# Mixture-of-experts routing in portions of three and four, its sum written to PSUM, the experts from slot 15 to 24, and the expert biases' product behind the third expert

## The chip, the cores and the metric

The kernel runs on one core of a Trainium2 chip. The metric is the device time of one execution in microseconds (us), lower being better. Five engines matter: PE (TensorE, matrix products into PSUM), DVE (VectorE), ACT (ScalarE), POOL (GpSimd) and SP, which issues the DMAs. They run side by side, each through its own list in order, and wait for each other by semaphores.

## The reference

The input is eight images of 128 channels by 64 x 64 pixels, and two layers are applied. What the change touches is the mixture of experts of layer 0, cut here to its core:

```python
x = x + L0_conv(ln_c(x))                  # 3x3 window attention, 8 heads, window outputs normed and summed
t = ln_t(tokens(x))
p = softmax(t @ router_w + router_b)      # 8 experts
top_p, top_i = top_k(p, 2)
top_p = top_p / sum(top_p)
x = x + sum_k top_p[k] * (t @ expert_w[top_i[k]] + expert_b[top_i[k]])
x = x + conv_along_channels(ln_c(x))      # 20 steps folded into one 128x128 matrix
# then: wx = ln_t(x) @ W.T, batch norm over all tokens,
# y_t = sigmoid(wx_t + y_{t-1} @ V.T) over 4096 pixels, x = x + y
```

All eight experts are computed for every pixel; the gates of the six that were not chosen are zero.

## The kernel before

**Chunks and rounds.** A chunk is eight rows of an image, 512 pixels. The 64 chunks go through a software pipeline, written as `rounds`. A round works on three chunks at once: `main` for chunk i (the attention's weighted values, windows, projection), `back` for chunk i - 1 (expert layer, convolution, projection for the recurrence) and `front` for chunk i + 1 (layer norm, q, k, v, score products). A `Fori` loop runs the same body for most of them. After the last round comes the recurrence, 4096 steps one after another, which the change does not touch.

**Slots.** Each engine runs over the same numbered slots s = 0 to 46 of a round and emits what belongs to it there, so the order of each engine's list is written out by hand. Slots 0 to 24 ("MIX") hold the 25 offsets of the 5 x 5 neighbourhood: in slot o PE spreads the attention weights of offset o + 3 into PSUM (`e_spread`, L722), and DVE multiplies those of offset o with the values (`ev`, or `win` for the middle row, both L1328). In the slots 8 to 14 PE writes each spread twice. Slots 26 and 27 start the sums over rows (`row_sums`: L1206, L1209; L1213 follows in slot 28), slots 28 to 36 ("NORM") the windows.

**POOL** adds the products of four of the five rows of offsets (`column_sums`, L507 to L519, five additions a row) as they become ready, raises variances to the power -1/2 for the norms in between (L485), and then, once L1213 is done, makes twelve score products for the next chunk (`products`, L497), which PE reduces (L644).

**Expert layer, back chunk.** DVE picks the two experts from the router's logits in eleven parts (`route`, twenty small instructions on 4 x 8 numbers a partition, each waiting for the one before it; `ROUTE_SLOTS` says which part stands in which slot). Part 7 adds 1 to the exponential that ACT took (L1266), part 8 takes the reciprocal (L1269), part 10 makes the gates (L1278) and the gates times the norm's scale, `gate_rs` (L1280). In slot `G_TURN` PE spreads the gate of expert 0 (L557, `gate_rs`) and turns all gates over (L557, `gate`) once ACT has copied them in slot `G_COPY`; ACT then copies the turned gates as `gT`. In the slots `XG` each expert e takes its turn: DVE scales the centred pixels by the spread gate (`xg`, L1297), PE spreads the gate of expert e + 1 into the same bank, and multiplies by the expert's weights (L771), all eight adding up in one PSUM bank. The product of gates and expert biases (L770) opened that sum. DVE adds the result to the pixels in slot 27 (`xa`, L1300).

**The front chunk** shares these slots: the norm's last product on DVE in slot 13 (L1079), k on PE in 14 (L615), q in 16 (L619), v in 25 (L624).

**Names.** `x` in slot 1 (L1286, one a round) is used below as the mark of a round.

Of the kernel before, what the change touches and what calls it, by code (L numbers as in the profile page):

```python
# [62 lines left out]
def program(nc, x_halo, valid, w_qkvT, w_projT, b_proj, ln1_g, ln1_b, ln2_g, ln2_b, router_w, router_b,  # L63
# [4 lines left out]
    with ExitStack() as ctx:  # L68
# [162 lines left out]
        X1 = 1  # L231

        A_SLOTS, B_SLOTS, C_SLOTS = (1, 2, 5, 7, 8, 8), (28, 29, 30, 31, 33, 34), (36, 36, 38, 39, 42, 43)
        LOGIT, G_COPY, G_TURN = 5, 14, 15
        ROUTE_SLOTS = [9 + part // 2 for part in range(11)]
        XG = [16, 17, 18, 19, 20, 21, 22, 23]
        AHEAD = 3
        VARY = [(0, 4), (4, 8), (8, WINS)]
        XA, XB, STATS = 27, 35, 45
# [315 lines left out]
        def _(pe):  # L555
# [186 lines left out]
            def back_pe(s, i, main):  # L742

                ln_pe("lnA", A_SLOTS, s, x1, "x1_ready", i)
                if s == LOGIT:
                    pe.wait_ge(S["lnA_cent"], i + 1)
                    pe.wait_ge(S["wx_ready"], i)
                    for t in range(TILES):
                        m = pe.matmul(psL[:, t, :], xc[:, P * t:P * t + P], rw[:], start=True, stop=True)
                    m.then_inc(S["logit_mm"], 1)  # L750
                if s in [G_TURN] + XG[:-1]:
                    e = ([G_TURN] + XG).index(s)
                    if e:
                        pe.wait_ge(S["xg_ready"], i * EXPERTS + e)
                    else:
                        pe.wait_ge(S["gs_ready"], i + 1)
                    for t in range(TILES):
                        m = turn(psA[:, 0, P * t:P * t + P], gate_rs[:, t, e:e + 1].to_broadcast([P, P]), ident[:])
                    m.then_inc(S["g_spread"], 1)
                if s == G_TURN:  # L760
                    pe.wait_ge(S["g_ready"], i + 1)
                    for t in range(TILES):
                        m = turn(psA[0:EXPERTS, 1, P * t:P * t + P], gate[:, t, :], ident[:])
                    m.then_inc(S["g_turned"], 1)
                if s in XG:
                    e = XG.index(s)
                    pe.wait_ge(S["xg_ready"], i * EXPERTS + e + 1)
                    if e == 0:
                        pe.wait_ge(S["gT_ready"], i + 1)
                        pe.matmul(psA[:, 1, :], eb[:], gT[:], start=True, stop=False)  # L770
                    pe.matmul(psA[:, 1, :], ew[:, e, :], xg[:, e % 2, :], start=False, stop=e == EXPERTS - 1)\  # L771
                        .then_inc(S["moe_mm"], 1)
                ln_pe("lnB", B_SLOTS, s, xa, "xa_ready", i)
                if s == B_SLOTS[5]:
                    pe.wait_ge(S["lnB_xn"], i + 1)
                    pe.matmul(psA[:, 1, :], conv_mT[:], xn[:], start=True, stop=True).then_inc(S["conv_mm"], 1)
                ln_pe("lnC", C_SLOTS, s, xb, "xb_ready", i)
                if s == C_SLOTS[5]:
                    pe.wait_ge(S["lnC_xn"], i + 1)
                    if main:  # L780
                        pe.wait_ge(S["rcT_ready"], i + 2)
                    pe.matmul(psA[:, 1, :], w_in[:], xn[:], start=True, stop=True).then_inc(S["wx_mm"], 1)

            def round_pe(i, main, front, back):
                j, m = i - 1, i + 1
                for s in range(END):
                    if main and MIX <= s < MIX + OFFS:
                        o = s - MIX
                        if o == 0:
                            pe.wait_ge(S["x1_ready"], i)  # L790
                        else:
                            pe.wait_ge(S["ev_ready"], i * OFFS + o)
                        if o + AHEAD == 4 * NB:
                            pe.wait_ge(S["eT_ready"], 4 * i + 3)
                        if o + AHEAD < OFFS:
                            e_spread(o + AHEAD, 2 if 8 <= o < G_TURN else 1)
                    if NORM <= s < NORM + WINS:
                        n = s - NORM
                        if main:
                            if n == 0:  # L800
                                pe.wait_ge(S["eT_ready"], 4 * i + 4)
                                r_spread(i, 0, 2)
                            if n + 1 < WINS:
                                r_spread(i, n + 1, 3 if n < 6 else 1)
                            pe.wait_ge(S["win_ready"], i * WINS + n + 1)
                            if n:
                                pe.wait_ge(S["sqy_ready"], i * WINS + n)
                            pe.matmul(psY, wproj[:], win[:, n // KW, n % KW, :], start=True, stop=True).then_inc(S["proj_mm"], 1)  # L808
                            if n in (4, 8):
                                var_y(i, n - 1)  # L810
                            if n == 5:
                                turn_var(i, 0)
                        if front:
                            reduce_scores(m, GROUPS[n])
                    if s == SOFT:
                        if main:
                            rs_spread(i, 0, front)
                            rs_spread(i, 1, front)
                            turn_var(i, 1)
                            rs_spread(i, 2, front)  # L820
                            var_y(i, WINS - 1)
                        if front:
                            turn_scores(m)
                    if SUM <= s < SUM + WINS:
                        n = s - SUM
                        if main:
                            if n == 0:
                                pe.wait_ge(S["vary_ready"], 3 * i + 3)
                            pe.wait_ge(S["u_ready"], i * WINS + n + 1)
                            if n + 3 < WINS:  # L830
                                rs_spread(i, n + 3, front)
                        if front and n == WINS - 2:

                            pe.wait_ge(S["eT_ready"], 4 * m + 2)
                            e_spread(0, 1)
                            e_spread(1, 1)
                        if front and n == WINS - 1:
                            e_spread(2, 1)
                        if main:
                            mm = pe.matmul(psF, wproj_g[:], win[:, n // KW, n % KW, :], start=n == 0, stop=n == WINS - 1)  # L840
                            if n == WINS - 1:
                                mm.then_inc(S["final_mm"], 1)
                            if n == 2:

                                pe.wait_ge(S["rc_ready"], i + 1)
                                pe.wait_ge(S["cnt_ready"], i + 1)
                                if back:
                                    pe.wait_ge(S["xb_ready"], j + 1)
                                for t in range(TILES):
                                    mm = turn(psA[0:2, 1, P * t:P * t + P], rc[:, t, :], ident[:])  # L850
                                mm.then_inc(S["rc_turned"], 1)
                            if n == 4:
                                pe.wait_ge(S["rcT_ready"], i + 1)
                                pe.matmul(psF, brow[:], rcT[:], start=False, stop=False)
                        if front and n == 3:
                            turn_e(m, 0)
                        if front and n == 5:
                            turn_e(m, 1)
                        if front and n == 8:
                            turn_r(m)  # L860
                    if back:
                        back_pe(s, j, main)
                    if front:
                        front_pe(s, m)
# [155 lines left out]
        def _(ve):  # L1020
# [200 lines left out]
            def route(i, part):  # L1221
# [40 lines left out]
                if part == 7:  # L1262
                    ve.wait_ge(S["route_step"], k + 11)
                    ve.tensor_tensor(psH, psM, per_tile(top[:, 4, :]), ALU.is_equal).then_inc(S["route_step"], 1)
                    ve.wait_ge(S["exp_ready"], i + 1)
                    ve.tensor_scalar(top[:, 5, :], top[:, 3, :], 1.0, None, ALU.add).then_inc(S["route_step"], 1)  # L1266
                if part == 8:
                    ve.wait_ge(S["route_step"], k + 13)
                    ve.reciprocal(psI[:, :, 0], top[:, 5, :]).then_inc(S["route_step"], 1)  # L1269
                    ve.wait_ge(S["route_step"], k + 14)  # L1270
                    ve.tensor_tensor(top[:, 6, :], top[:, 3, :], psI[:, :, 0], ALU.mult).then_inc(S["route_step"], 1)
                if part == 9:
# [175 lines left out]
```

## Time and profile before

| what | value |
|---|---|
| median of 3 runs | 8147.86 us (8146.34 to 8149.38) |
| profiled execution, its own time | 8154.06 us |
| its span | 8152.3 us |
| busy: PE, DVE, ACT, POOL | 7205.1, 4814.8, 2340.4, 3632.9 us |
| granted TensorE clock, mean | 0.976 of full |
| DMA | 128.85 MB, 16 GB/s |

The span is what the profiler saw of the engines; the execution's own time lies 1.76 us above it. An engine's share of busy time is a mean over two unlike parts: DVE and POOL are busy in the 64 rounds and nearly idle in the recurrence behind them. What an edit in the rounds is worth must be read inside a round, from what each engine waits for there.

### The profile page before, as it was taken

The numbers are of one execution on the slowest core, as the hardware profiler recorded it, in microseconds if no ns is written. First come the engines' busy times: TensorE is split into PE (matmuls) and PEld (weight loads), VectorE is DVE, ScalarE is ACT, GpSimd is POOL, SyncE is SP. The second block draws the span as 40 slices with busy tenths as digits, with TensorE's granted clock in tenths as the row PEclk, the third lists the DMA queues.
The fourth block names the chain that finished last, engine by engine and source line by source line (L and its number), as shares of the span: only waits on it lengthen the run. The fifth ranks groups of instructions, "written<-read, shape, count | busy, mean of one in ns | idle before, by whom it ended". The sixth has DMA issues, their size and how long they took to land.

```text
span 8152.3 us, 170010 instructions
## 1 busy us (share of the span) xinstructions
PE 7205.1 (88%) x61196; PEld 3607.4 (44%) x61901; DVE 4814.8 (59%) x8044; ACT 2340.4 (29%) x6594; POOL 3632.9 (45%) x2669
## 2 busy tenths in 40 slices
PE   6888889888888888888888888888899999999998
PEld 3444444444444444444444444444444444444444
DVE  5878887888788878887888888888600000000000
ACT  1222222222222222222222222222133333333333
POOL 4665666566556655665566566656300000000000
PEclk8999999999999999999999999999899999999999
DMA  0000000000000000000000000000000000000000
GB/s 14 12 12 18 12 12 12 18 12 12 12 17 12 12 16 13 12 12 16 13 12 12 16 13 12 12 16 13 16 18 23 23 23 23 21 23 23 23 23 18
DMA packets 149313, 128.85 MB, mean 16 GB/s; under 512 B 16024, under 2 KB 116512, under 8 KB 149280
## 3 DMA queue, kind: packets, MB, share of 16 engines
q1 hardware_dynamic: 149280, 128.43, 5.1%
q8 instruction: 19, 0.31, 0.0%
q14 instruction: 14, 0.11, 0.0%
HBM read 78.07 MB, written 50.33 MB: 16 GB/s over the span
## 4 chain that ended last, share of the span: by engine, by line
PE 38%; issue 32%; DVE 15%; POOL 10%; DMA 2%; ACT 2%; DVEq 0%; POOLq 0%; SPq 0%; ACTq 0%
PE ps L557 8%; POOL prod_p L497 7%; PE ps L771 4%; PE ps L722 4%; PE ps L840 3%; PE ps L644 3%; PE ps L808 3%; DMA out<-hs 2%; PE ps L563 2%; PE ps L615 2%; POOL rs L485 1%; DVE win L1209 1%; POOL hs L364 1%; PE ps L705 1%; DVE win L1213 1%
## 5 line engine op out<-in xcount | busy, mean ns | idle before, releaser
L497 POOL TENSOR_TENSOR prod_p<-q,k_pad 128x512 f32<-128x512 f32 x768 | 1131.6, 1508 | 484.8 <-DVE win L1213 475.2
L294 DVE TENSOR_SCALAR ps<-hs,tiny 128x256 f32<-128x256 f32 x128 | 93.7, 733 | 2117.8 <-ACT hs L348 2114.1
L336 PE MATMUL ps<-spread,ident_b 128*128 128x512 bf16 x3415 | 1327.6, 390 | 0.2 <-issue 0.2
L328 PE MATMUL ps<-hs,v_rec 128*32 128x8 f32 x32768 | 1017.8, 186 | 211.7 <-ACT hs L348 208.9
L348 ACT ACTIVATE hs<-ps 128x8 f32<-128x8 f32 x4096 | 725.9, 177 | 1521.1 <-PE ps L328 1521.1
L328 PEld LDWEIGHTS ps<-hs,v_rec 128*32 128x32 f32 x32768 | 644.7, 108 | 1115.5 <-ACT hs L348 1115.1
L364 POOL TENSOR_TENSOR hs<-hs 128x256 f32<-128x256 f32 x128 | 109.2, 853 | 2137.2 <-ACT hs L348 2137.2
L1328 DVE TENSOR_TENSOR ev<-ps,v_pad 128x512 f32<-128x512 f32 x1280 | 847.8, 685 | 82.8 <-PE ps L722 78.6
L722 PE MATMUL ps<-eT,spread 120*128 120x512 bf16 x2048 | 644.2, 394 | 150.3 <-DVE win L1328 127.9
L543 POOL TENSOR_TENSOR rsy<-vary,minus_half 128x16 f32<-128x16 f32 (+1 forms) x192 | 433.2, 2268 | 554.9 <-DVE vary L1163 554.9
L695 PE MATMUL ps<-rT,spread 72*128 72x512 bf16 x1408 | 415.3, 392 | 290.3 <-DVE win L1337 290.3
L507 POOL TENSOR_TENSOR hs_a<-ev 128x512 f32<-128x512 f32 x192 | 243.9, 1270 | 871.9 <-DVE ev L1328 871.9
L808 PE MATMUL ps<-win,wproj 128*128 128x512 f32 x1152 | 617.7, 618 | 1.1 <-ACT hs_b L984 0.9
L840 PE MATMUL ps<-win,wproj_g 128*128 128x512 f32 x1152 | 589.0, 593 | 0.0
L485 POOL TENSOR_TENSOR rs<-var,minus_half 128x4 f32<-128x4 f32 (+1 forms) x256 | 373.7, 1460 | 456.4 <-DVE var L1064 395.8
L644 PE MATMUL ps<-prod_d,head_sum 128*32 128x512 f32 x1664 | 550.1, 620 | 3.5 <-DVE prod_d L1093 3.4
L644 PE MATMUL ps<-prod_p,head_sum 128*32 128x512 f32 x1536 | 549.1, 622 | 0.0
L1093 DVE TENSOR_TENSOR prod_d<-ps,k_pad 128x512 f32<-128x512 f32 x832 | 539.2, 679 | 12.5 <-ACT ps L909 11.3
L771 PE MATMUL ps<-xg,ew 128*128 128x512 f32 x1024 | 534.3, 608 | 0.0
L1297 DVE TENSOR_TENSOR xg<-xc,ps 128x512 f32<-128x512 f32 x512 | 351.8, 687 | 280.6 <-PE ps L557 261.3
L336 PEld LDWEIGHTS ps<-spread,ident_b 128*128 128x128 bf16 x4120 | 394.1, 96 | 90.0 <-issue 2.1
L1337 DVE TENSOR_TENSOR win<-win,ps 128x512 f32<-128x512 f32 x576 | 391.1, 679 | 37.0 <-PE ps L695 32.2
(217 smaller groups left out, 11621.5 us busy)
## 6 DMA issues: line engine op xcount, KB each, us to landing
xh<-x_halo SPq DMA_DIRECT2D x64, 384.0 KB, 3.3
xres<-x_halo SPq DMA_DIRECT2D x64, 256.0 KB, 3.4
xb_scratch<-xb SPq DMA_DIRECT2D x64, 256.0 KB, 3.6
wx_scratch<-wx SPq DMA_DIRECT2D x64, 256.0 KB, 2.0
hs<-wx_scratch SPq DMA_DIRECT2D x32, 512.0 KB, 3.9
hs<-xb_scratch SPq DMA_DIRECT2D x32, 512.0 KB, 4.2
out<-hs SPq DMA_DIRECT2D x32, 512.0 KB, 4.9
ok<-valid SPq DMA_DIRECT2D x64, 20.0 KB, 1.7
```

The source lines that it names most:

```text
L328: m = pe.matmul(psZ[32 * g:32 * g + 32, h, IMGS * j:IMGS * (j + 1)], v_rec[:, 32 * g:32 * g + 32], prev, start=False, stop=True, skip_grou ...
L336: pe.matmul(ps[:, 7, :], ident_b[:], spread[:, 0:4, :], start=True, stop=True, skip_group_check=True)
L348: ac.activation(y[:, h, j, :], psZ[:, h, IMGS * j:IMGS * (j + 1)], ACT.Sigmoid).then_inc(S["y_ready"], 1)
L497: pl.tensor_tensor(rows(prod_p[:, n % POOL_RING, :]), rows(q[:]), head_shift(k_pad, SEQ[BY_POOL[n]]), ALU.mult).then_inc(S["prod_pool"], 1)
L557: return pe.matmul(dst, src, idn, start=True, stop=True, is_transpose=True)
L644: pe.matmul(psP[32 * g:32 * g + 32, T, :], head_sum[:, m4, :], src, start=m4 == 0, stop=last)\
L722: m = pe.matmul(psE[:, o % 4, :], spread[0:ge, o % NB, :], eT[:, o // NB, :], start=True, stop=True)
L771: pe.matmul(psA[:, 1, :], ew[:, e, :], xg[:, e % 2, :], start=False, stop=e == EXPERTS - 1)\
L808: pe.matmul(psY, wproj[:], win[:, n // KW, n % KW, :], start=True, stop=True).then_inc(S["proj_mm"], 1)
L840: mm = pe.matmul(psF, wproj_g[:], win[:, n // KW, n % KW, :], start=n == 0, stop=n == WINS - 1)
L1093: ve.tensor_tensor(rows(prod_d[:, n % DVE_RING, :]), rows(psQ), head_shift(k_pad, SEQ[kk]), ALU.mult).then_inc(S["prod_dve"], 1)
L1328: ve.tensor_tensor(rows(ev_row[dy][:, o % NB, :]), rows(psE[:, o % 4, :]), head_shift(v_pad, o), ALU.mult)\
```

## The change

The routing's parts move: three parts each in slots 9 and 10, one in 11, four in 12, in place of two a slot from 9 to 13 and one in 14. The gates are copied in slot 12 (14 before) and turned in slot 13 (15 before). The experts stand in slots 15, 16, 17, 19, 20, 21, 22 and 24 (16 to 23 before). L1266's sum goes to PSUM in place of SBUF. The biases' product no longer opens the experts' sum but is added behind the third expert. The doubled spreads stay in slots 8 to 14, now by a constant.

```diff
-        LOGIT, G_COPY, G_TURN = 5, 14, 15
-        ROUTE_SLOTS = [9 + part // 2 for part in range(11)]
-        XG = [16, 17, 18, 19, 20, 21, 22, 23]
+        BIAS_BEHIND = 2
+        LOGIT, G_COPY, G_TURN = 5, 12, 13
+        ROUTE_SLOTS = [9, 9, 9, 10, 10, 10, 11, 12, 12, 12, 12]
+        XG = [15, 16, 17, 19, 20, 21, 22, 24]
...
                     if e == 0:
                         pe.wait_ge(S["gT_ready"], i + 1)
-                        pe.matmul(psA[:, 1, :], eb[:], gT[:], start=True, stop=False)
-                    pe.matmul(psA[:, 1, :], ew[:, e, :], xg[:, e % 2, :], start=False, stop=e == EXPERTS - 1)\
+                    pe.matmul(psA[:, 1, :], ew[:, e, :], xg[:, e % 2, :], start=e == 0, stop=e == EXPERTS - 1)\
                         .then_inc(S["moe_mm"], 1)
+                    if e == BIAS_BEHIND:
+                        pe.matmul(psA[:, 1, :], eb[:], gT[:], start=False, stop=False)
...
-                            e_spread(o + AHEAD, 2 if 8 <= o < G_TURN else 1)
+                            e_spread(o + AHEAD, 2 if 8 <= o < 15 else 1)
...
-                    ve.tensor_scalar(top[:, 5, :], top[:, 3, :], 1.0, None, ALU.add).then_inc(S["route_step"], 1)
+                    ve.tensor_scalar(psI[:, :, 1], top[:, 3, :], 1.0, None, ALU.add).then_inc(S["route_step"], 1)
...
-                    ve.reciprocal(psI[:, :, 0], top[:, 5, :]).then_inc(S["route_step"], 1)
+                    ve.reciprocal(psI[:, :, 0], psI[:, :, 1]).then_inc(S["route_step"], 1)
```

Line numbers of the changed kernel lie one or two above those of before (L1266 becomes L1268). On DVE, from the end of the routing to the first expert, the list of before reads so, with L1328 the product of one offset and L1079 the front chunk's norm:

```order
L1264 TENSOR_TENSOR ps<-ps,top 128x32
L1266 TENSOR_SCALAR top<-top 128x4
L1328 TENSOR_TENSOR win<-ps,v_pad 128x512
L1269 RECIPROCAL ps<-top 128x4
L1271 TENSOR_TENSOR top<-top,ps 128x4
L1274 TENSOR_TENSOR ps<-ps,top 128x32
L1275 TENSOR_TENSOR hot<-hot,ps 128x32
L1079 TENSOR_TENSOR xc<-xc,ps 128x768
L1328 TENSOR_TENSOR win<-ps,v_pad 128x512
L1278 TENSOR_TENSOR ps<-ps,hot 128x32
L1280 TENSOR_TENSOR gate_rs<-ps,rs 128x32
L1328 TENSOR_TENSOR ev<-ps,v_pad 128x512 x2
```

And the same place on DVE of the changed kernel, where L1330 is the product of an offset and L1081 the norm:

```order
L1266 TENSOR_TENSOR ps<-ps,top 128x32
L1268 TENSOR_SCALAR ps<-top 128x4
L1271 RECIPROCAL ps<-ps 128x4
L1273 TENSOR_TENSOR top<-top,ps 128x4
L1276 TENSOR_TENSOR ps<-ps,top 128x32
L1277 TENSOR_TENSOR hot<-hot,ps 128x32
L1280 TENSOR_TENSOR ps<-ps,hot 128x32
L1282 TENSOR_TENSOR gate_rs<-ps,rs 128x32
L1330 TENSOR_TENSOR win<-ps,v_pad 128x512
L1081 TENSOR_TENSOR xc<-xc,ps 128x768
L1330 TENSOR_TENSOR win<-ps,v_pad 128x512
L1330 TENSOR_TENSOR ev<-ps,v_pad 128x512
```

`gate_rs` is now made two products of offsets and the norm earlier, and the sum's output is `ps`, not `top`. On PE, from slot 12 on, the list of before has k's product (L615) ahead of the gates:

```order
L557 MATMUL ps<-ident,rs 128x128 x6
L722 MATMUL ps<-eT,spread 128x512 x4
L615 MATMUL ps<-xc,wqkv 128x384 x2
L722 MATMUL ps<-eT,spread 128x512
L557 MATMUL ps<-ident,gate_rs 128x128 x4
L557 MATMUL ps<-ident,gate 8x128 x4
L722 MATMUL ps<-eT,spread 128x512
L557 MATMUL ps<-ident,gate_rs 128x128 x4
L770 MATMUL ps<-gT,eb 128x512
L771 MATMUL ps<-xg,ew 128x512
L619 MATMUL ps<-xc,wqkv 128x512
L722 MATMUL ps<-eT,spread 128x512
```

In the changed kernel PE reads so from the same place to the first expert's product (L616 is k's product, L558 a turn, L723 a spread):

```order
L558 MATMUL ps<-ident,rs 128x128 x6
L723 MATMUL ps<-eT,spread 128x512 x2
L558 MATMUL ps<-ident,gate_rs 128x128 x4
L558 MATMUL ps<-ident,gate 8x128 x4
L723 MATMUL ps<-eT,spread 128x512 x2
L616 MATMUL ps<-xc,wqkv 128x384 x2
L723 MATMUL ps<-eT,spread 128x512
L558 MATMUL ps<-ident,gate_rs 128x128 x4
L771 MATMUL ps<-xg,ew 128x512
```

And from there past the third expert, with the biases' product (L774) and q's (L620):

```order
L723 MATMUL ps<-eT,spread 128x512
L558 MATMUL ps<-ident,gate_rs 128x128 x4
L771 MATMUL ps<-xg,ew 128x512
L620 MATMUL ps<-xc,wqkv 128x512
L723 MATMUL ps<-eT,spread 128x512
L558 MATMUL ps<-ident,gate_rs 128x128 x4
L771 MATMUL ps<-xg,ew 128x512
L774 MATMUL ps<-gT,eb 128x512
L723 MATMUL ps<-eT,spread 128x512 x2
```

Both turns of gates now stand ahead of k's product, and the biases' product comes after three experts, next to slot 18, in which no expert stands.

## Rows read from the trace of the kernel before

**Rows 1.** Chain of waits in one round: start us, us, what.

```profile
2129.65 2.50 POOL rs L485
```

**Rows 2.** POOL in time: start, us, engine, line, op, count, idle before.

```profile
2085.94 1.26 POOL L507 TENSOR_TENSOR hs_a<-ev 128x512 f32<-128x512 f32 x1
...
2098.20 1.27 POOL L507 TENSOR_TENSOR hs_a<-ev 128x512 f32<-128x512 f32 x1
...
2103.11 1.26 POOL L519 TENSOR_TENSOR hs<-ev,hs_a 128x512 f32<-128x512 f32 x1
2111.92 1.57 POOL L497 TENSOR_TENSOR prod_p<-q,k_pad 128x512 f32<-128x512 f32 x1 [7.54 <-DVE win L1213]
```

**Rows 3.** DVE in time, the same round, routing to the first row sum.

```profile
2073.98 0.69 DVE L1286 TENSOR_TENSOR x<-xres,ps 128x512 f32<-128x512 f32 x1 [0.96 <-PE ps L840]
...
2081.94 0.16 DVE L1075 TENSOR_SCALAR var<-ps 128x6 f32<-128x6 f32 x1 [0.42 <-PE ps L604]
...
2083.39 0.19 DVE L1245 TENSOR_REDUCE top<-ps 128x4 f32<-128x32 f32 x1
2083.50 0.68 DVE L1328 TENSOR_TENSOR win<-ps,v_pad 128x512 f32<-128x512 f32 x1
...
2086.03 1.19 DVE L1266 TENSOR_SCALAR top<-top 128x4 f32<-128x4 f32 x1
...
2090.24 0.69 DVE L1328 TENSOR_TENSOR ev<-ps,v_pad 128x512 f32<-128x512 f32 x1
...
2096.64 0.69 DVE L1297 TENSOR_TENSOR xg<-xc,ps 128x512 f32<-128x512 f32 x1 [2.33 <-PE ps L557]
...
2105.35 1.75 DVE L1206 TENSOR_TENSOR vs<-hs 128x1536 f32<-128x1536 f32 x1
```

**Rows 4.** DVE in time: the marks of rounds and one more first row sum.

```profile
178.40 0.69 DVE L1286 TENSOR_TENSOR x<-xres,ps 128x512 f32<-128x512 f32 x1 [0.80 <-PE ps L840]
...
357.72 0.69 DVE L1286 TENSOR_TENSOR x<-xres,ps 128x512 f32<-128x512 f32 x1 [0.96 <-PE ps L840]
...
390.70 1.75 DVE L1206 TENSOR_TENSOR vs<-hs 128x1536 f32<-128x1536 f32 x1
...
2163.48 0.69 DVE L1286 TENSOR_TENSOR x<-xres,ps 128x512 f32<-128x512 f32 x1 [0.96 <-PE ps L840]
...
5774.38 0.69 DVE L1286 TENSOR_TENSOR x<-xres,ps 128x512 f32<-128x512 f32 x1 [0.80 <-PE ps L840]
```

**Rows 5.** Stretch table: us; busy PE, PEld, DVE, ACT, POOL; granted clock; DMA, GB/s.

```profile
357.72:390.70 32.98, 29.49 (x138) 16.34 (x136) 25.65 (x56) 6.99 (x11) 26.98 (x22) 0.95 0.00 0
```

**Rows 6.** The line of the sum, L1266: duration ns least/median/largest, all rounds.

```profile
L1266 DVE TENSOR_SCALAR top<-top x64: 158/1194/1201, 191.2 to 5856.6; 128x4 f32<-128x4 f32 x64
```

**Rows 7.** PE in time, the same round, the first experts.

```profile
2092.34 0.65 PE L557 MATMUL ps<-ident,gate_rs 128*128 128x128 f32 x4
2092.91 1.12 PE L770 MATMUL ps<-gT,eb 8*128 8x512 f32 x2
2093.97 1.12 PE L771 MATMUL ps<-xg,ew 128*128 128x512 f32 x2
...
2096.01 0.60 PE L557 MATMUL ps<-ident,gate_rs 128*128 128x128 f32 x4
2096.44 1.02 PE L771 MATMUL ps<-xg,ew 128*128 128x512 f32 x2
2097.30 0.38 PE L722 MATMUL ps<-eT,spread 120*128 120x512 bf16 x1
```

**Rows 8.** DVE's first row sum and POOL's last column sum, first and last chunk.

```profile
118.63 7.68 DVE L1206 TENSOR_TENSOR vs<-hs 128x1536 f32<-128x1536 f32 x1 [2.97 <-POOL hs L519]
...
123.42 1.27 POOL L519 TENSOR_TENSOR hs<-ev,hs_a 128x512 f32<-128x512 f32 x1
...
5801.22 1.28 POOL L519 TENSOR_TENSOR hs<-ev,hs_a 128x512 f32<-128x512 f32 x1
...
5802.26 1.85 DVE L1206 TENSOR_TENSOR vs<-hs 128x1536 f32<-128x1536 f32 x1
```

## The prediction

> **What bounds the kernel now.** I read first the chain of waits inside one round. From the first score product to the norm behind the last it runs on POOL: the twelve products and then L485, which ends at 2129.65 + 2.50 = 2132.15 [rows 1]. Next POOL's own rows: it adds columns without a break until 2103.11 + 1.26 = 2104.37, stands idle for 7.54 us, and starts its first product at 2111.92, released by DVE's L1213 [rows 2]. So what sets a round is when DVE gets through its row sums, and these follow directly on the experts. Then DVE's rows from the mark of the round at 2073.98 to L1206 at 2105.35, 31.37 us [rows 3]. The reader is to see three things there: the sum L1266 takes 1.19 us for four numbers a partition; the third expert waits 2.33 us for PE; and L1206 starts 0.98 us after POOL's last column sum ended.
>
> Rounds are not all alike. From the first mark at 178.40 to the last at 5774.38 are 62 rounds, 90.26 us in the mean [rows 4]. In the round marked 357.72, L1206 starts 32.98 us after the mark in place of 31.37 [rows 3, 4]; the granted clock of that stretch is 0.95 of full [rows 5], a stretch of about 3.3 us at the lower of the two levels (1.2 in place of 2.4 GHz; 0.05 x 2 x 32.98). It costs 1.61 us. The round from 2073.98 to 2163.48 took 89.50 us [rows 3, 4]. If what the mean round takes more lies in this stretch, as in these two, L1206 starts in the mean 31.37 + (90.26 - 89.50) = 32.13 us behind the mark.
>
> **The change, part by part.** I carry times of the round marked 2073.98 forward.
>
> *Routing up to slot 12.* Slot 9 gets two more small instructions. They fit into 0.42 us in which DVE waited for PE before L1075 [rows 3]; no loss. A small instruction lasts 0.19 us (L1245), and one that needs its result starts about then; an unrelated one follows 0.11 us after its start (2083.39 to 2083.50) [rows 3]. Packing four or six in a row loses a few tenths of 0.11 us in each slot, and saves the same where fewer slots have any; I take the sum of that as zero.
>
> *The sum L1266.* Its duration is 1.194 us in the median and 0.158 at the least [rows 6], and in the row shown it ends at 2087.22, within 0.02 us of POOL's L507 (2085.94 + 1.26 = 2087.20) [rows 2, 3]. So it waits for POOL's instruction, and works for 0.16. With its output in PSUM I take 0.16, a gain of 1.03 us for DVE, because small instructions with an operand in PSUM take 0.16 and 0.19 under the same additions of POOL (L1075, L1245) [rows 3]. Were it to wait as before, the gain would be nothing; both ends are kept. The Trainium skill, SBUF — State Buffer, § Who interferes with whom, says that a one-source instruction from SBUF to SBUF can enter a two-port mode and then needs a port pair shared with GpSimd, held by one of the two for a whole instruction; PSUM as output leaves that mode. By that rule the wait goes entirely, a gain of 1.03; by its own row alone it could be anything from 0 to 1.03.
>
> *Gates and k.* Parts 7 to 10 all stand in slot 12. `gate_rs` was done 2090.24 - 0.02 = 2090.22; it now is ahead of the products of slots 13 and 14 and of the norm, so by my count done at 2086.90. PE waits for it in slot 13, with slot 14's spreads and k's product queued behind. Until k can start, the norm L1079 must be done anyway: slot 13's product at 2086.8, the norm at 2087.4, done 2088.4. PE has the two turns (0.43 us each, as 2096.01 to 2096.44 [rows 7]) and two spreads done by 2088.3. So k is not delayed, and cover is 0.1 us. DVE starts slot 15's product at 2088.9 where it was 2090.24 [rows 3], 1.35 us earlier, and expert 0 follows in that slot: scaled by 2090.2, where PE's second spread of a gate began at 2092.34 [rows 7]. That spread now starts at 2090.25, 2.1 us earlier.
>
> *Biases behind the third expert.* L770 takes PE from 2092.91 to 2093.97, 1.06 us, plus 0.13 of gap before it [rows 7]. The product is moved, not removed: PE still does it once. PE bounds this stretch: gate spread 0.43, product 0.86 (2096.44 to 2097.30), one spread 0.22 in each expert's slot. DVE's wait of 2.33 before expert 2 was biases, first product and q together; now q alone and the biases alone fall between experts, beside free slot 18. The total of PE's work is as before, with one spread more behind the first turn (0.22). From the start of the ring to expert 7: it took 2092.34 to L1206 at 2105.35, 13.0 us; it starts at 2090.25 and takes 12.9 to 13.2. DVE is thus ready for L1206 at about 2103.2, 2.15 us earlier.
>
> *Where it stops.* POOL still adds until 2104.37: its chain starts from offset 4's product and is not touched. L1206 has two inputs in SBUF. In the first chunk, where no experts stand in its way, it started at 118.63 and ended at 126.31, 1.62 us after POOL's last addition (123.42 + 1.27 = 124.69). In the last chunk it ended at 5804.11, 1.61 us after POOL's (5802.50) [rows 8]. So it does not get through before POOL stops, and works for 1.61 us then. It will end at 2104.37 + 1.61 = 2105.98 where it ended at 2107.10: 1.12 us a round. The other 1.1 us of DVE's lead are lost in that wait, and they are cover: everything above may be 1.1 us worse with no effect, the sum in SBUF included.
>
> *Lower clock.* In rounds like that marked 357.72 the experts slipped by 1.61 us. POOL's last row of additions starts at 2098.20 and needs slot 19's product, done at 2096.64 + 0.61 + 0.68 = 2097.93 [rows 2, 3]: 0.27 us of cover, so POOL slipped too. Now PE is less idle in slots 12 to 15 and slot 19's product is over 2 us earlier, so a slip of 1.61 no longer reaches POOL. The mean gain is then not 1.12 but 33.88 (32.13 + 1.75) less 32.01 (2105.98 less 2073.98): 1.87 us. Some loss stays in rounds whose lower clock falls on the first slots, ahead of POOL's chain; I allow 0.15.
>
> *Sum.* 62 rounds x 1.72 us = 107 us. From 8154.06, the profiled execution's own time, that gives 8047; this execution lies 6.2 us above the median of the runs, so against the median 8147.86 I predict 8041.
>
> **The rivals.**
>
> 1. *L1206 gets in between two additions of POOL.* For it: L1266 did get in at an addition's end [rows 2, 3]; DVE's arrival at 2103.2 is only 0.1 us behind the start of POOL's last addition, 2103.11. Against it: 7.68 us of waiting through five additions [rows 8]. If it arrives before and is let in, it ends at 2104.8, POOL's last addition at 2106.0, and L1209, which also has two inputs in SBUF, at 2107.6 in place of 2109.4. That is 0.6 us a round more than forecast: 62 x 2.35 = 146, 8002 us. The Trainium skill, same section, has the pair go to whoever starts first, for one whole instruction; read strictly, that is this rival, and the first chunk's row disagrees with it. Chance 0.15.
>
> 2. *The clock does not improve.* Rounds with a lower clock in the stretch stay as frequent and still cost something (in the first slots, where POOL's chain starts, the experts' cover doesn't help). Then only the 1.12 us is gained, 62 x 1.12 = 69, 8079 us; between this and the forecast all values are possible. For it: PE is done with the experts and v some 1.6 us earlier and the windows come only 1.1 us earlier, so its gap between them grows. Against it: its idle time in slots 12 to 15 falls. Chance 0.22.
>
> 3. *No change.* DVE arrives only at 2105.3: the routing saves nothing because the sum still takes 1.19 us and PE's waits for gates cost 1.1 us more than counted. Then 8148 less up to 20. It needs two errors; chance 0.05.
>
> 4. *Slower.* The lower clock falls into the experts' stretch in every round, and twice. Each time costs 1.61 us, so DVE would arrive at 2106.4, L1206 would end at 2108.2, 34.2 us behind the mark against 33.88: 62 x 0.3 = 19 us more, 8167. It decides against the change once the arrival slips by more than 2.8 us (past 2106.1). For it: products of gates with 8 and 128 columns stand closer together. Against it: no round shown lost more than 1.6. Chance 0.04.
>
> **How the numbers follow.** The forecast with gains of 1.4 to 1.9 us a round (8030 to 8061) has 0.54, rival 1 0.15, rival 2 0.22, rivals 3 and 4 0.09. The range from 7998 to 8088 takes in the forecast, most of rival 2 and most of rival 1. Within 0.2% (16 us, about what a measurement of this kernel can tell from no change) lies rival 3; faster has the first three cases.
>
> **What would show it.** After the change: the sum's line at 0.16 us in every round; L1206 (L1208) starting about 1.2 us before POOL's last addition ends and lasting 2.7 to 2.9 us; POOL's idle time before its products 6.4 us in place of 7.54; the wait of 2.33 before the third expert gone, two smaller ones before experts 2 and 3; marks 88.4 us apart in most rounds, where it was 89.5 to 91. I am wrong if L1208 lasts 1.75 us as before, if POOL's additions end at another distance from the mark than 30.4 us, or if marks lie 90 apart.

## The result, and the profile after

| | before | after |
|---|---|---|
| median of 4 runs each, same chip | 8148.62 us (8146.34 to 8152.95) | 8057.28 us (8056.73 to 8058.02) |
| profiled execution, its own time | 8154.06 us | 8057.6 us |
| span | 8152.3 us | 8055.9 us |
| mean granted clock | 0.976 | 0.979 |

The ratio is 0.9887, with a 95% interval of 0.987 to 0.9904. The kernel became 91.3 us faster; 107 us were forecast.

The marks of rounds, DVE in time, answer to [rows 4] (L1288 was L1286):

```profile
177.61 0.69 DVE L1288 TENSOR_TENSOR x<-xres,ps 128x512 f32<-128x512 f32 x1 [0.80 <-PE ps L842]
...
355.78 0.69 DVE L1288 TENSOR_TENSOR x<-xres,ps 128x512 f32<-128x512 f32 x1 [0.96 <-PE ps L842]
...
444.17 0.69 DVE L1288 TENSOR_TENSOR x<-xres,ps 128x512 f32<-128x512 f32 x1 [0.96 <-PE ps L842]
...
533.82 0.69 DVE L1288 TENSOR_TENSOR x<-xres,ps 128x512 f32<-128x512 f32 x1 [0.96 <-PE ps L842]
...
5680.53 0.69 DVE L1288 TENSOR_TENSOR x<-xres,ps 128x512 f32<-128x512 f32 x1 [0.80 <-PE ps L842]
```

The third round (355.78 to 444.17) takes 88.39 us, the fourth 89.65. From the first mark to the last shown lie 62 rounds again, 88.76 us in the mean where it was 90.26 [rows 4]. That is 1.50 us a round or 93 us. It has two parts. The undisturbed round fell from 89.50 to 88.39, which makes 69 us in 62 rounds. What the mean round takes more than the undisturbed one fell from 0.76 to 0.37 us, which makes 24 us.

DVE in the third round, from the routing to the first row sum (L1268 is the sum, L1208 the row sum):

```profile
367.37 0.15 DVE L1268 TENSOR_SCALAR ps<-top 128x4 f32<-128x4 f32 x1
...
368.53 0.19 DVE L1282 TENSOR_TENSOR gate_rs<-ps,rs 128x32 f32<-128x32 f32 x1
...
370.69 0.68 DVE L1330 TENSOR_TENSOR ev<-ps,v_pad 128x512 f32<-128x512 f32 x1
371.29 0.68 DVE L1299 TENSOR_TENSOR xg<-xc,ps 128x512 f32<-128x512 f32 x1
...
374.23 0.69 DVE L1299 TENSOR_TENSOR xg<-xc,ps 128x512 f32<-128x512 f32 x1 [0.23 <-PE ps L558]
...
376.61 0.69 DVE L1299 TENSOR_TENSOR xg<-xc,ps 128x512 f32<-128x512 f32 x1 [0.49 <-PE ps L558]
...
379.49 0.69 DVE L1299 TENSOR_TENSOR xg<-xc,ps 128x512 f32<-128x512 f32 x1 [1.60 <-PE ps L558]
...
384.93 2.88 DVE L1208 TENSOR_TENSOR vs<-hs 128x1536 f32<-128x1536 f32 x1
387.73 0.67 DVE L1302 TENSOR_TENSOR xa<-x,ps 128x512 f32<-128x512 f32 x1
388.33 1.74 DVE L1211 TENSOR_TENSOR win<-hs,vs 128x1536 f32<-128x1536 f32 x1
```

And POOL's last column sum and first product there:

```profile
384.90 1.30 POOL L520 TENSOR_TENSOR hs<-ev,hs_a 128x512 f32<-128x512 f32 x1
392.63 8.27 POOL L498 TENSOR_TENSOR prod_p<-q,k_pad 128x512 f32<-128x512 f32 x6 [6.43 <-DVE win L1215]
```

The wait of 2.33 us before the third expert [rows 3] is now 0.23; before the fourth stands 0.49, behind q's product, and before the fifth 1.60, behind the biases' product. DVE comes to L1208 29.15 us behind the mark (31.37 before, [rows 3]). Until 386.20 POOL still adds; L1208 lasts 2.88 us where it took 1.75 and ends at 387.81, 1.61 us behind POOL. POOL's first product starts 36.85 us behind the mark, where it was 37.94 (2111.92 less 2073.98) [rows 2, 3]. All 64 executions of L1268 take 152 to 156 ns; before, the median was 1194 [rows 6].

The fourth round lost 1.26 us against the third. PE in time there:

```profile
475.71 0.60 PE L696 MATMUL ps<-rT,spread 72*128 72x512 bf16 x2
479.26 1.46 PE L696 MATMUL ps<-rT,spread 72*128 72x512 bf16 x3 [2.95 <-DVE win L1339]
480.51 1.91 PE L810 MATMUL ps<-win,wproj 128*128 128x512 f32 x2
482.22 1.92 PE L564 MATMUL ps<-xa,cent_w 128*128 128x512 f32 x2
```

The same first group in the third round, at the full clock:

```profile
390.85 0.82 PE L696 MATMUL ps<-rT,spread 72*128 72x512 bf16 x3 [2.94 <-DVE win L1339]
```

Stretch table of both places (us; busy PE, PEld, DVE, ACT, POOL; granted clock; DMA, GB/s):

```profile
478.50:485.50 7.00, 6.24 (x11) 2.65 (x12) 4.81 (x7) 0.69 (x1) 4.47 (x4) 0.52 0.00 0
390.00:397.00 7.00, 5.82 (x24) 2.13 (x25) 6.97 (x11) 2.25 (x4) 4.37 (x4) 1.00 0.00 0
```

For 7 us the fourth round has 0.52 of the clock, practically its lower level (1.2 of 2.4 GHz). The clock is down at 478.50 already, within a gap of PE of 2.95 us that ends at 479.26; the three spreads behind it take 1.46 us in place of 0.82. DVE then stands waiting:

```profile
485.44 0.69 DVE L1339 TENSOR_TENSOR win<-win,ps 128x512 f32<-128x512 f32 x1 [2.17 <-PE ps L696]
```

Such a loss falls on 15 of the 62 rounds, nearly every fourth (89.6 to 89.7 us). The very first takes 89.6 as well, with the lower clock at its beginning, 7 us behind the mark; the others take 88.4 to 88.6. 16 times about 1.2 us is 19 us. The gap in front was 2.41 us in the kernel before, PE in time:

```profile
2110.14 0.82 PE L695 MATMUL ps<-rT,spread 72*128 72x512 bf16 x3 [2.41 <-DVE win L1337]
```

### The profile page after: what moved, and what is told of

It is laid out like the page before. It is cut to its first block, busy times and chain, and to the rows that moved or that the text cites. A ratio compares the mean times of both kernels' runs of the same rounds, so it can differ in the third digit from the quotient of the medians.

```text
span 8055.9 us, 169948 instructions
## 1 busy us (share of the span) xinstructions
PE 7151.2 (89%) x61196; PEld 3573.9 (44%) x61901; DVE 4836.7 (60%) x8044; ACT 2340.5 (29%) x6594; POOL 3609.2 (45%) x2669
## 4 chain that ended last, share of the span: by engine, by line
PE 43%; issue 31%; DVE 17%; POOL 5%; DMA 2%; ACT 2%; DVEq 1%; SPq 0%; POOLq 0%; ACTq 0%
PE ps L558 8%; PE ps L771 4%; PE ps L723 4%; PE ps L810 3%; PE ps L842 3%; PE ps L645 3%; POOL prod_p L498 2%; PE ps L696 2%; DVE prod_d L1095 2%; DMA out<-hs 2%; PE ps L564 2%; PE ps L706 2%; DVE win L1211 1%; POOL hs L365 1%; DVE win L1339 1%
## 5 line engine op out<-in xcount | busy, mean ns | idle before, releaser
L498 POOL TENSOR_TENSOR prod_p<-q,k_pad 128x512 f32<-128x512 f32 x768 | 1108.0, 1478 | 413.6 <-DVE win L1215 405.0
L1330 DVE TENSOR_TENSOR ev<-ps,v_pad 128x512 f32<-128x512 f32 x1280 | 841.9, 684 | 83.1 <-PE ps L723 80.1
L723 PE MATMUL ps<-eT,spread 120*128 120x512 bf16 x2048 | 616.3, 383 | 80.3 <-DVE win L1330 64.3
L696 PEld LDWEIGHTS ps<-rT,spread 72*128 72x128 bf16 x1408 | 112.2, 101 | 735.0 <-DVE win L1339 561.4
```

The costliest lines, as they stand in the source:

```text
L498: pl.tensor_tensor(rows(prod_p[:, n % POOL_RING, :]), rows(q[:]), head_shift(k_pad, SEQ[BY_POOL[n]]), ALU.mult).then_inc(S["prod_pool"], 1)
L696: m = pe.matmul(psW, spread[0:gr, n % KW, :], rT[:, n // KW, :], start=True, stop=True)
L723: m = pe.matmul(psE[:, o % 4, :], spread[0:ge, o % NB, :], eT[:, o // NB, :], start=True, stop=True)
L1330: ve.tensor_tensor(rows(ev_row[dy][:, o % NB, :]), rows(psE[:, o % 4, :]), head_shift(v_pad, o), ALU.mult)\
```

## The experiments

The theory: DVE comes to its first row sum earlier, and the round ends up bound by POOL's last column sum, behind which the row sum starts its work (**lock**); what remains of the forecast was lost in the stretch at the lower clock behind PE's gap (**gap**). The rivals: the reordering alone brings it, or the sum alone; the place of the biases' product matters; the row sum could get in between two of POOL's additions.

**e1_sum_only.** Before, with the sum in PSUM alone.

```diff
-                    ve.tensor_scalar(top[:, 5, :], top[:, 3, :], 1.0, None, ALU.add).then_inc(S["route_step"], 1)
+                    ve.tensor_scalar(psI[:, :, 1], top[:, 3, :], 1.0, None, ALU.add).then_inc(S["route_step"], 1)
...
-                    ve.reciprocal(psI[:, :, 0], top[:, 5, :]).then_inc(S["route_step"], 1)
+                    ve.reciprocal(psI[:, :, 0], psI[:, :, 1]).then_inc(S["route_step"], 1)
```

> The kernel before with one edit: the routing's sum goes to PSUM. Theory (POOL's column sums are what stops the gain): DVE reaches the first row sum 1.03 us earlier, so right at the end of POOL's last addition, and a round is 1.0 us shorter; rounds with a lower clock in the experts' stretch keep most of their loss (0.3 to 1.6 us). Together 62 to 85 us faster than before, 8063 to 8086. Rival (the new slots carry the gain, the sum is hidden behind other waits): under 20 us faster, 8128 or more. The sum's line at 0.16 us in each round in either case.

Measured: 8059.95 us beside 8154.55 before on the same chip, ratio 0.9886 [0.987, 0.9903]. The round marked 354.48, DVE and POOL:

```profile
384.81 1.75 DVE L1206 TENSOR_TENSOR vs<-hs 128x1536 f32<-128x1536 f32 x1
```

```profile
383.60 1.28 POOL L519 TENSOR_TENSOR hs<-ev,hs_a 128x512 f32<-128x512 f32 x1
```

L1206 starts 30.33 us behind the mark, 1.04 earlier than before, just as POOL ends its last addition (384.88). The sum alone takes the undisturbed round to 88.47 us, and the mean round to 88.72: 94.6 us off, more than I had expected of it, as what the mean round takes beyond the undisturbed one fell along with it (0.76 to 0.25 us). In the kernel before, the clock falls 16 us behind the mark in 27 of the 62 rounds; here it does so in none. In 16 rounds it falls 7 us behind the mark, for about 7 us, and these rounds take 89.2 to 89.4 us, up to 0.9 more than the undisturbed one.

**e2_order_only.** The changed kernel with the sum in SBUF as before.

```diff
-                    ve.tensor_scalar(psI[:, :, 1], top[:, 3, :], 1.0, None, ALU.add).then_inc(S["route_step"], 1)
+                    ve.tensor_scalar(top[:, 5, :], top[:, 3, :], 1.0, None, ALU.add).then_inc(S["route_step"], 1)
...
-                    ve.reciprocal(psI[:, :, 0], psI[:, :, 1]).then_inc(S["route_step"], 1)
+                    ve.reciprocal(psI[:, :, 0], top[:, 5, :]).then_inc(S["route_step"], 1)
```

> The changed kernel with the routing's sum back in SBUF; slots, experts and biases as changed. Theory: DVE is then up to 1.03 us later, but had 1.2 us of cover before POOL's last addition ends, so the time stays within 10 us of the changed kernel, 8050 to 8067. Rival (the sum is worth its 1.03 us here too): 62 us slower than the changed kernel, about 8120.

Measured: 8056.91 us beside 8154.55, ratio 0.9881 [0.9864, 0.9897]. The sum and the row sum on DVE:

```profile
368.99 0.44 DVE L1268 TENSOR_SCALAR top<-top 128x4 f32<-128x4 f32 x1
...
386.83 2.59 DVE L1208 TENSOR_TENSOR vs<-hs 128x1536 f32<-128x1536 f32 x1
```

In its new place the sum in SBUF takes 0.44 us, 0.28 more than its work of 0.16 (0.43 in the median of 64). The row sum starts 29.44 us behind the mark (357.39) and ends at 32.03, as in the changed kernel. So each half of the change alone gives the whole gain, and the two don't add.

**e3_bias_first.** The changed kernel, with the biases' product opening the sum again.

```diff
-                    pe.matmul(psA[:, 1, :], ew[:, e, :], xg[:, e % 2, :], start=e == 0, stop=e == EXPERTS - 1)\
+                        pe.matmul(psA[:, 1, :], eb[:], gT[:], start=True, stop=False)
+                    pe.matmul(psA[:, 1, :], ew[:, e, :], xg[:, e % 2, :], start=False, stop=e == EXPERTS - 1)\
...
-                    if e == BIAS_BEHIND:
-                        pe.matmul(psA[:, 1, :], eb[:], gT[:], start=False, stop=False)
```

> The changed kernel with the biases' product back ahead of the first expert. Theory: it is the same work on PE in another place, and DVE's arrival at the first row sum has 1.2 us of cover: within 8 us of the changed kernel. The wait before the second expert grows by about 1.2 us, that before the third shrinks. Rival (the product's place is worth its 1.06 us a round): 60 us slower, about 8118.

Measured: 8060.54 us (8055.57 to 8062.72) beside 8154.55, ratio 0.9884 [0.9867, 0.99], 3 us from the changed kernel and within its own spread. DVE waits longer before the third expert, 1.48 us, and comes to the row sum at 29.25 us behind the mark in place of 29.15:

```profile
2152.21 0.69 DVE L1298 TENSOR_TENSOR xg<-xc,ps 128x512 f32<-128x512 f32 x1 [1.48 <-PE ps L558]
```

The wait is made up for behind it, before the fifth expert, where 1.60 us become 0.44. The expectation had the growth before the second expert and the saving before the third. The product's place is worth nothing here.

**e4_gap_filled.** The changed kernel, with the window weights' first spread written ten times in place of twice, to fill PE's gap (its result is the same).

```diff
-                                r_spread(i, 0, 2)
+                                r_spread(i, 0, 10)
```

> The changed kernel; in PE's idle time between the value product and the windows the first spread of the window weights is written ten times in place of twice (8 more products of 512 columns, about 1.7 us of the 2.95 us idle). Theory (in every fourth round the clock falls behind this idle time, DVE waits 2.17 us for the second window's spread, and the round takes 89.62 us in place of 88.45): the fall goes away, all rounds take 88.4 to 88.5 us, 15 x 1.15 = 17 us faster than the changed kernel, 8037 to 8043. Rival (the fall comes from elsewhere, or only moves): within 5 us of 8057, or slower as the filling delays PE.

Measured: 8054.34 us (8051.85 to 8056.34) beside 8154.55, ratio 0.9878 [0.9862, 0.9895]. PE at the place of the gap:

```profile
473.83 2.32 PE L696 MATMUL ps<-rT,spread 72*128 72x512 bf16 x10
477.18 0.82 PE L696 MATMUL ps<-rT,spread 72*128 72x512 bf16 x3 [1.03 <-DVE win L1339]
```

The gap is down to 1.03 us, the fourth round no longer loses there and there is no round of 89.6 us left. But only 3 us came of it. Stretch table of that round (mark 441.41), its beginning and behind the gap:

```profile
448.00:455.50 7.50, 7.50 (x30) 4.74 (x29) 6.38 (x26) 0.40 (x2) 6.56 (x7) 0.54 0.00 0
474.50:482.00 7.50, 6.14 (x24) 2.29 (x26) 7.47 (x10) 1.92 (x4) 3.04 (x3) 1.00 0.00 0
```

The lower clock now falls on the round's beginning, 6.6 to 14.1 us behind the mark, with PE busy throughout; the 28 rounds so hit take 88.9 to 89.2 us. That the gap is the place where the loss arises is borne out; that closing it saves the loss is not. The lower clock went elsewhere. A stretch of 7 us at the lower clock that begins in this gap is found in no round where the gap is 2.41 us (before, e1), in 6 where it is 2.65 (e2), in 13 with 2.84 (e3) and 15 with 2.92 (the changed kernel; medians). But e6 below has 8 such rounds with a gap of 2.41, so its length alone does not decide it.

**e6_before_filled.** The kernel before, with PE's idle time in slots 13 and 14 filled by eight and five equal spreads in place of two. It asks whether idle time there draws the lower clock into the experts' stretch [rows 5].

```diff
-                            e_spread(o + AHEAD, 2 if 8 <= o < G_TURN else 1)
+                            e_spread(o + AHEAD, (8 if o == 13 else 5 if o == 14 else 2) if 8 <= o < G_TURN else 1)
```

> The kernel before, with PE's idle time in slots 13 and 14 filled by nine more writes of the same spreads (8 and 5 times in place of twice). Theory (in half of the rounds the clock falls there and costs 1.5 us): those falls go, a round takes 89.5 to 89.9 us in the mean in place of 90.26, 25 to 45 us faster than before, 8105 to 8125. Rival (idle time there has nothing to do with it): same as before within 8 us, or slower if the spreads delay k's product.

Measured: 8147.91 us (10 runs) beside 8151.55 (13 runs), ratio 0.9996 [0.9987, 1.0006]: no change. The stretch at the lower clock that [rows 5] holds, 16 us behind the mark, is gone from all 62 rounds. In the round marked 533.04 it lies at the beginning, and once more 38 us behind the mark:

```profile
540.00:547.50 7.50, 7.50 (x28) 4.37 (x28) 6.33 (x22) 0.21 (x1) 6.83 (x6) 0.54 0.00 0
549.00:554.00 5.00, 4.88 (x25) 2.68 (x23) 3.87 (x9) 1.69 (x3) 5.00 (x6) 1.00 0.00 0
571.00:574.50 3.50, 3.50 (x6) 1.27 (x5) 3.49 (x5) 0.69 (x1) 2.25 (x2) 0.51 0.00 0
```

That round takes 90.8 us, the mean round 90.15. PE's waits at the filled place were 1.65 and 0.86 us (2087.87 and 2089.34 in the round of [rows 3]); in a round of this kernel with the full clock at that place they are 0.36 and 0.21:

```profile
367.89 1.25 PE L722 MATMUL ps<-eT,spread 120*128 120x512 bf16 x5 [0.36 <-DVE win L1328]
369.36 1.56 PE L615 MATMUL ps<-xc,wqkv 128*128 128x384 f32 x4 [0.21 <-DVE xc L1079]
```

Filling PE moved the lower clock, here too, and won nothing, where 25 to 45 us had been expected.

**e5_short_sums.** The changed kernel, with POOL's last two additions cut to 32 of 512 pixels. It leaves the rest of these two sums out (their buffer is set to zero once at the start) and asks whether POOL's end is what bounds the round.

```diff
...
+                n = 32 if dy == POOL_ROWS - 1 else PIX
-                pl.tensor_tensor(o[:, 1, :], e[:, 3, :], a[:, 0, :], ALU.add).then_inc(S["hsum_step"], 1)
+                pl.tensor_tensor(o[:, 1, 0:n], e[:, 3, 0:n], a[:, 0, 0:n], ALU.add).then_inc(S["hsum_step"], 1)
...
-                pl.tensor_tensor(o[:, 2, :], e[:, 2, :], a[:, 1, :], ALU.add).then_inc(S["hsum_step"], 1)
+                pl.tensor_tensor(o[:, 2, 0:n], e[:, 2, 0:n], a[:, 1, 0:n], ALU.add).then_inc(S["hsum_step"], 1)
```

> The changed kernel with POOL's last two column additions of a round (fourth row of offsets) over 32 of the 512 pixels, and that buffer zeroed once at the start; it leaves the rest of those two sums out. Theory (POOL's last addition holds DVE's first row sum): POOL ends about 2.3 us earlier, DVE's L1208 then waits for nothing and takes 1.75 us where it took 2.87, and a round is 1.1 us shorter: 68 us faster than the changed kernel, about 7989, falls of the clock aside (15 us). Rival (the row sum is slow for another reason, or something else ends the stretch): within 10 us of 8057.

Measured: 7974.06 us beside 8151.55, ratio 0.9782 [0.9765, 0.9798], 83 us below the changed kernel. DVE and POOL in the round marked 353.51:

```profile
382.65 1.75 DVE L1210 TENSOR_TENSOR vs<-hs 128x1536 f32<-128x1536 f32 x1
```

```profile
381.65 0.24 POOL L522 TENSOR_TENSOR hs<-ev,hs_a 128x32 f32<-128x32 f32 x1
```

DVE comes at 29.14 us as before, POOL is done, and the row sum takes 1.75 us again and ends at 30.89 in place of 32.03. So the 1.1 us it lasts longer in the changed kernel are wait for POOL, and the undisturbed round is that much shorter (87.28 in place of 88.39), 69 us in 62 rounds. Most of the rest of the 83 us is a smaller loss to the lower clock: the mean round takes 0.17 us more than the undisturbed one, in place of 0.37.

**e7_q_late.** The changed kernel, with q's product moved behind the experts, so that DVE comes earlier still: the test of whether the row sum gets in between two additions.

```diff
-        ... F_K, F_Q, F_VAL = 3, 5, 7, 9, 12, 13, 14, 16, COLS
+        ... F_K, F_Q, F_VAL = 3, 5, 7, 9, 12, 13, 14, 24, COLS
```

> The changed kernel with the front chunk's q product and its copy moved from slot 16 to slot 24, behind the experts. PE's ring of experts is 0.86 us shorter, so DVE reaches its first row sum about 0.85 us earlier, before POOL's last addition starts. Theory (DVE stays out until POOL stops, as in the first chunk): L1208 lasts 3.7 us, its end stays where it is. PE's idle time before the windows shrinks by about 0.9 us and the clock falls less often there: 0 to 17 us faster than the changed kernel. Rival (DVE gets in at the end of the addition before the last): L1208 ends about 1.2 us earlier, POOL's last addition 1.6 us later, and a round is 0.6 us shorter, 37 us faster, about 8020.

Measured: 8053.31 us (8051.47 to 8056.87) beside 8151.55, ratio 0.988 [0.9863, 0.9896]. DVE and POOL in the round marked 353.75:

```profile
382.04 3.73 DVE L1208 TENSOR_TENSOR vs<-hs 128x1536 f32<-128x1536 f32 x1
```

```profile
381.66 1.27 POOL L518 TENSOR_TENSOR hs<-ev,hs_a 128x512 f32<-128x512 f32 x1
382.88 1.27 POOL L520 TENSOR_TENSOR hs<-ev,hs_a 128x512 f32<-128x512 f32 x1
```

DVE comes while L518 runs, is not let in at 382.9, and ends at 385.77, 1.62 us behind L520. PE's gap before the windows is 1.6 us, and in no round does a stretch of 7 us at the lower clock begin in it any more; but 37 of the 62 have such a stretch 7 us behind the mark, and take 88.8 to 89.2 us. Side by side, in us behind the mark:

| kernel | row sum starts | lasts | ends | POOL's last addition ends |
|---|---|---|---|---|
| e1_sum_only | 30.33 | 1.75 | 32.08 | 30.40 |
| e2_order_only | 29.44 | 2.59 | 32.03 | 30.42 |
| after | 29.15 | 2.88 | 32.03 | 30.42 |
| e7_q_late | 28.29 | 3.73 | 32.02 | 30.40 |
| e5_short_sums | 29.14 | 1.75 | 30.89 | 28.38 |

The first four arrivals are 2.04 us apart and the ends 0.06 us.

**e8_xa_first.** If DVE must wait for POOL anyway, it can do something else meanwhile. e7 with the last expert in slot 23, and `xa` (L1302, 0.67 us), which stood between the two row sums, ahead of the first.

```diff
-        XG = [15, 16, 17, 19, 20, 21, 22, 24]
+        XG = [15, 16, 17, 19, 20, 21, 22, 23]
...
-        XA, XB, STATS = 27, 35, 45
+        XA, XB, STATS = 26, 35, 45
```

> As e7_q_late, and DVE adds the experts' result (xa) ahead of the first row sum, with the last expert in slot 23. Theory (DVE's wait for POOL's last addition is time in which it can do xa, which needs no second operand from SBUF): xa's 0.60 us come off the chain behind POOL's last addition, a round is 0.5 to 0.6 us shorter: 31 to 37 us faster than the changed kernel, and up to 17 us more if the clock no longer falls before the windows, 8003 to 8026. Rival (xa waits for the last expert longer than POOL adds): within 10 us of 8057 or slower.

Measured: 8017.25 us (8015.63 to 8020.01) beside 8151.55, ratio 0.9836 [0.9819, 0.9852]: 40 us below the changed kernel and 36 below e7. The slot of the last expert moved along with `xa`, and the two were not run apart. DVE in the round marked 352.58:

```profile
381.81 0.69 DVE L1302 TENSOR_TENSOR xa<-x,ps 128x512 f32<-128x512 f32 x1 [0.62 <-PE ps L771]
382.42 2.22 DVE L1208 TENSOR_TENSOR vs<-hs 128x1536 f32<-128x1536 f32 x1
384.67 1.76 DVE L1211 TENSOR_TENSOR win<-hs,vs 128x1536 f32<-128x1536 f32 x1
```

and PE's gap, now 1.80 us:

```profile
387.20 0.82 PE L696 MATMUL ps<-rT,spread 72*128 72x512 bf16 x3 [1.80 <-DVE win L1339]
```

The first row sum ends at 32.06 as ever, but the second follows at once. The undisturbed round falls to 87.95 us and the mean to 88.11: 0.64 us a round less than the changed kernel, of which 0.44 are the undisturbed round's, and the rest a smaller loss to the lower clock.

## Why the prediction was right, and where it missed

The forecast was 8041 in a range of 7998 to 8088, with faster at 0.91; measured were 8057.28 us.

- **The sum in PSUM.** Forecast 0.16 us, measured 0.15 in all rounds. The end at which it would still wait did not come about. By the Trainium skill, SBUF — State Buffer, § Who interferes with whom, a DVE instruction with at most one SBUF input, outside the two-port modes, does not contend with GpSimd. The trace agrees for the sum with its output in PSUM (152 to 156 ns, under the same additions of POOL).
- **Gates and k.** `gate_rs` was forecast done 12.92 us behind the mark and is done at 12.94 (368.72); slot 15's product, forecast at 14.92, starts at 14.91. DVE's arrival at L1208, forecast at 29.2, is 29.15. The waits between the experts lie otherwise than forecast: two small ones before experts 2 and 3 were to be left, and there are 0.49 us before the fourth and 1.60 before the fifth. It did no harm, as PE's whole stretch of experts took 12.91 us (from its second spread of a gate, L558 at 372.02, to L1208 at 384.93), forecast as 12.9 to 13.2.
- **The biases' product** costs and brings nothing (e3).
- **Where it stops.** The row sum was forecast to end 1.61 us behind POOL's last addition and does so in the changed kernel, e2 and e7 (1.61 to 1.62 us, with three arrivals); in e1, where it comes just as POOL ends, it is 1.68. Rival 1, that it gets in between two additions, is refuted: in e7 DVE stands waiting as the boundary passes. By the Trainium skill, same section, whoever issues first has the shared pair for the whole instruction; read strictly, that would give this rival, and the measurement decides against that reading. The undisturbed round was forecast 1.12 us shorter and is 1.11 shorter (89.50 to 88.39).
- **What was taken as two gains is one.** The prediction counted 2.15 us of lead and called half of it cover. e1 and e2 show how much that is: the sum alone reaches the bound, and so does the new order alone.
- **Lower clock: the term that missed.** The step counted the whole 0.76 us a round that the lower clock cost before as won, because a slip in the experts' stretch would no longer reach POOL, and allowed 0.15 us for what remains, in the first slots. That reason was not put to the test: the fall 16 us behind the mark, found before in 27 of the 62 rounds, is in none of them after, so there was no slip for the cover to absorb. And the allowance was too small: the mean round takes 0.37 us more than the undisturbed one. The missing 0.22 us make 14 us in 62 rounds, of the 16 us between forecast and result. The loss arises in every fourth round in another place than allowed for, at PE's gap before the windows, which grew from 2.41 to 2.95 us. Rival 2 had named that mechanism in its "for it" (PE done earlier, the windows not as much), and I gave it a chance but no term in the sum. With it, 16 rounds of about 1.2 us, the forecast would have been within a few us.
- **The reason given for the clock** does not carry the gain: less idle time of PE in slots 12 to 15 was to bring fewer falls. The changed kernel does spend less time at the lower clock, 222 us in the 62 rounds where it was 304; but e6, with 427 us, is no slower than the kernel before. It took that idle time away in the old kernel without the change, and the time stayed (8147.91 beside 8151.55). The fall changed its place. In e1, where the sum alone is quicker, the fall left that place too, and there the new places were cheap. So the idle time has to do with where the clock falls, and not, or not alone, with what that costs. That 0.37 us were lost in place of 0.76 is measured; why is not shown.
- The sentence that no round shown lost more than 1.6 us holds for DVE's arrival at the row sum (1.61). The round marked 357.72 as a whole took 91.20 us, 1.70 more than the undisturbed one, and e6 has rounds of 91.8, so it was no bound.

Open: what decides in which part of a round the lower clock falls. Four kernels with PE's idle time filled or shortened (e4, e6, e7, e8) had it elsewhere each time, at a cost of 0.16 to 0.64 us a round. A kernel that steers it on purpose wasn't tried.

## What to carry to other kernels

When a DVE instruction with two SBUF inputs follows a chain of GpSimd instructions, take the end of the chain plus the instruction's own time as the bound, however early DVE arrives, and fill the wait with DVE work that takes one operand from PSUM (e8: 36 us beside e7, the last expert's slot moved along with it). Before adding the gains of two edits, run each by itself: here the sum alone and the order alone each gave the whole. Carry the gap that an edit opens on PE as a term of its own, and don't pay for closing it before a run shows that the lower clock doesn't just fall elsewhere.

## What the runs showed of the hardware

- A DVE addition with two SBUF inputs was kept out across the boundary between two GpSimd additions set close together (3.73 us, e7), as it was through five [rows 8]. It ended 1.61 to 1.68 us after GpSimd stopped.
- A tiny DVE instruction from SBUF to SBUF (4 numbers a partition) took 1.19 us in one place, ending with a GpSimd addition [rows 2, 3], and 0.44 in another (e2). With its output in PSUM it took 0.15 us in both places (e1 and the changed kernel).
- The lower clock came also in stretches in which PE was busy throughout (7.50 of 7.50 us at 0.54, e4 and e6). What a stretch at the lower clock costs goes by its place. About 7 us of it cost 1.2 us at PE's gap (88.39 to 89.63 in the changed kernel), where DVE waited for PE, and 0.5 to 0.9 at the beginning of a round (e1, e4). About 3.4 us of it cost up to 1.5 us when it lay 16 us behind the mark (89.50 to 90.98 in the kernel before), nothing when it lay 37 us behind it (the undisturbed rounds of that kernel have it there), and 0.1 us 50 us behind it (88.39 to 88.49 in the changed kernel).
